# A fused RWKV and mixture-of-experts block: only the two chosen experts, and two loops made one stream

## The diff under test

The two best experts of each token are found for 4 units (a group) at a time. Every token's row (256 channels, its gate, padding) is written twice by an indirect DMA from GpSimd into a table in HBM that is sorted by expert, each expert's rows starting at a tile of 128; a group has 40 such tiles, and the table is filled with zeros beforehand. TensorE takes tiles in pairs: it transposes them, ScalarE and VectorE make the high and low part, TensorE loads the tile's expert number into a register and multiplies by that expert's weights alone, VectorE multiplies by the gate, and the result goes to a second table in HBM. Indirect DMAs that add in flight gather two rows for each token. The two loops become 11 unrolled steps of ten slots; each slot holds a tenth of a unit's channel mix, two to three steps behind the unit's recurrence, and a pair of expert tiles in 40 of the slots. The weights' raw copy is overwritten by their low part; squares move to GpSimd and several operations of the recurrence from GpSimd to VectorE.

```diff
--- before.py
+++ after.py
+G = 2
+GU = NU // G
+GT = GU * TU
+SLOTS = 2 * GT + E
+PAIRS = SLOTS // 2
+NP = G * PAIRS
+ROWS = SLOTS * P
+R = C + 4
+def item_of(step, slot):
+    if slot < 5:
+        return step - 3, 5 + slot
+    return step - 2, slot - 5
+HIDDEN_OF_ITEM = [0, 1, None, None, 2, 3, 4, 5, 6, 7]
+def pair_slots():
+    found = {}
+    first = [(s, i) for s in range(2, 5) for i in range(10) if s > 2 or i >= 5]
+    second = [(s, i) for s in range(5, 8) for i in range(10)]
+    for g, at in enumerate((first, second)):
+        for n in range(PAIRS):
+            found[at[n * len(at) // PAIRS]] = g * PAIRS + n
+    return found
...
+        xs = [nc.dram_tensor(f"xs{g}", (ROWS, R), f32, kind="Internal").ap() for g in range(G)]
+        ys = [nc.dram_tensor(f"ys{g}", (ROWS, C), f32, kind="Internal").ap() for g in range(G)]
...
+            def load_pair(p):
+                g, n = p // PAIRS, p % PAIRS
+                if n == 0:
+                    for u in range(g * GU, (g + 1) * GU):
+                        sp.wait_ge(scattered[u], 2 * TU * 16)
+                from_zero(sp, o_read, p - 1)
+                sp.dma_start(xsb[:, p % 2], xs[g][2 * n * P:2 * (n + 1) * P, :].rearrange(
+                    "(t p) r -> p t r", p=P)).then_inc(xs_loaded[p % 2], 16)
+            def store_pair(p):
+                g, n = p // PAIRS, p % PAIRS
+                sp.wait_ge(o_read, p + 1)
+                sp.dma_start(ys[g][2 * n * P:2 * (n + 1) * P, :].rearrange("(t p) c -> p t c", p=P),
+                             yo[:, p % 2, :].rearrange("p (t c) -> p t c", t=2)).then_inc(ys_stored[p % 2], 16)
...
-            def experts(u, f):
...
+            def moe_turn(p, s, i):
+                pe.wait_ge(xs_loaded[p % 2], 16 * (p // 2 + 1))
+                from_zero(pe, o_read, p)
+                if s < 4:
+                    pe.wait_ge(lg_ready, 7 if (s, i) < (3, 4) else NU)
+                    pe.wait_ge(pos_ready, 1 if (s, i) < (3, 8) else 2)
                 for k in range(KC):
+                    for t in range(2):
+                        at = k * 2 * P + t * P
+                        last = turn(moe_bank[:, at:at + P], xsb[:, p % 2, t, k * P:(k + 1) * P], ident)
+                last.then_inc(moeT_done, 1)
+            def moe_mix(p):
+                g, n = p // PAIRS, p % PAIRS
+                if n == 0:
+                    pe.wait_ge(te_ready, 2 * (g + 1))
                     pe.wait_ge(be_ready, 1)
+                pe.wait_ge(xs_hi_ready, p + 1)
+                pe.wait_ge(xs_lo_ready, p + 1)
+                for t in range(2):
+                    i = 2 * n + t
+                    e = pe.value_load(te[0:1, g, i:i + 1], min_val=0, max_val=E - 1)
+                    ps = moe_bank[:, t * C:(t + 1) * C]
+                    mul(ps, one_hot[:, g, i:i + 1].to_broadcast([2 * E, P]), be2[:, :], start=(t == 0), stop=False,
+                        skip_group_check=True)
+                    for k in range(KC):
+                        at = bass.ds(e * C + (WE0 + k * E * C), C)
+                        hi, lo = xs_hi[:, k, t * P:(t + 1) * P], xs_lo[:, k, t * P:(t + 1) * P]
+                        mul(ps, hi, w_hi[:, at], start=False, stop=False, skip_group_check=True)
+                        mul(ps, hi, w_lo[:, at], start=False, stop=False, skip_group_check=True)
+                        last = mul(ps, lo, w_hi[:, at], start=False, stop=(k == KC - 1), skip_group_check=True)
+                last.then_inc(o_done, 1)
+            def item(s, i):
+                w, m = item_of(s, i)
+                if 0 <= w < NU:
+                    if HIDDEN_OF_ITEM[m] is None:
+                        receptance(w, m)
+                    else:
+                        hidden(w, m)
+                if m >= 4:
+                    if 0 <= w < NU:
+                        values(w, HIDDEN_OF_ITEM[m] - 2)
+                elif m < 2 and 0 <= w - 1 < NU:
+                    values(w - 1, HB - 2 + m)
+            def step(s):
+                u, f, b = s, s + 1, s - 1
+                mix(s, 0)
+                if u < NU:
+                    project_kv(u, 0)
+                    if u <= 2:
+                        for i in range(1, 4):
+                            project_kv(u, i)
+                item(s, 0)
+                next_turn(s, 0)
+                mix(s, 1)
+                if 2 < u < NU:
+                    project_kv(u, 1)
+                if 0 <= b < NU:
+                    turn_y(b, (xx_own, xx_count(min(b + 1, NU - 1))))
+                item(s, 1)
...
+                next_turn(s, 4)
+                mix(s, 5)
+                item(s, 5)
+                next_turn(s, 5)
+                mix(s, 6)
+                if u < NU:
+                    project_r(u, 0)
+                item(s, 6)
+                next_turn(s, 6)
+                mix(s, 7)
+                item(s, 7)
+                if u < NU:
+                    project_r(u, 1)
...
+            def moe_hi(s, i):
+                p = following_pair(s, i)
+                if p is not None:
+                    act.wait_ge(moeT_done, p + 1)
+                    act_fn(xs_hi[:, :, :], moe_bank[:, :].rearrange("p (k n) -> p k n", k=KC),
+                           ACT.Copy).then_inc(xs_hi_ready, 1)
+            def item(s, i):
+                w, m = item_of(s, i)
+                if not 0 <= w < NU:
+                    return
+                j = HIDDEN_OF_ITEM[m]
+                act.wait_ge(kc_done, ITEMS * w + m + 1)
+                if j is None:
+                    from_zero(act, zr_ready, 2 * (w - 1) + m - 1)
+                    act_fn(rc[:, m - 2, :], kc_bank[m % 2][:, :], ACT.Sigmoid).then_inc(kc_read, 1)
+                    return
+                n = HB * w + j
+                from_zero(act, vv_done, n - 2)
+                act_fn(sq_raw(n), kc_bank[m % 2][:, :], ACT.Relu).then_inc(kc_read, 1)
+                act.wait_ge(kc_read, ITEMS * w + m + 1)
+                act_fn(sq_hi[:, n % 3, :], sq_raw(n), ACT.Square).then_inc(sq_hi_ready, 1)
...
-            def add_expert(u, par, i):
...
+            def moe_lo(s, i):
+                p = following_pair(s, i)
+                if p is not None:
+                    dve.wait_ge(xs_hi_ready, p + 1)
+                    tt(xs_lo[:, :, :], moe_bank[:, :].rearrange("p (k n) -> p k n", k=KC), xs_hi[:, :, :],
+                       ALU.subtract).then_inc(xs_lo_ready, 1)
+            def moe_out(s, i):
+                if (s, i) in PAIR_AT:
+                    p = PAIR_AT[s, i]
+                    dve.wait_ge(o_done, p + 1)
+                    from_zero(dve, ys_stored[p % 2], 16 * (p // 2))
+                    tt(yo[:, p % 2, :].rearrange("p (t c) -> p t c", t=2),
+                       moe_bank[:, :].rearrange("p (t c) -> p t c", t=2),
+                       xsb[:, p % 2, :, C:C + 1].to_broadcast([P, 2, C]), ALU.mult).then_inc(o_read, 1)
...
+            def square(s, i):
+                w, m = item_of(s, i)
+                if not 0 <= w < NU or HIDDEN_OF_ITEM[m] is None:
+                    return
+                n = HB * w + HIDDEN_OF_ITEM[m]
+                pool.wait_ge(sq_hi_ready, n + 1)
+                tt(sq_raw(n), sq_raw(n), sq_raw(n), ALU.mult).then_inc(sqf_ready, 1)
+            def scatter(u, n, t):
+                g, a = u // GU, (u % GU) * TU
+                if t == 0:
+                    pool.wait_ge(gate_set, 2 * GU * g + GU * n + u % GU + 1)
+                pool.indirect_dma_start(xs[g][:, :], bass.IndirectOffsetOnAxis(
+                    ap=posu[:, g, n, a + t:a + t + 1], axis=0), source(u, t), None).then_inc(scattered[u], 16)
+            def gather(u, n, t):
+                g, a = u // GU, (u % GU) * TU
+                if t == 0 and n == 0:
+                    for i in range(2):
+                        pool.wait_ge(ys_stored[i], 16 * PAIRS * (g + 1) // 2)
+                    if u not in GATHER_FIRST:
+                        pool.wait_ge(zr_ready, 2 * u + 2)
+                    pool.wait_ge(gathered[u], 16)
+                if t == 0 and n == 1:
+                    pool.wait_ge(gathered[u], 16 + TU * 16)
+                pool.indirect_dma_start(z[:, u, t, 0:C], None, ys[g][:, :], bass.IndirectOffsetOnAxis(
+                    ap=posu[:, g, n, a + t:a + t + 1], axis=0), compute_op=ALU.add).then_inc(gathered[u], 16)
+            def moves(s, i):
+                if s == 1 and 3 <= i <= 6:
+                    n, u = 0, i - 3
+                elif s == 1 and i >= 7:
+                    n, u = 1, i - 7
+                elif s == 2 and i == 0:
+                    n, u = 1, 3
+                elif s == 4 and i < 8:
+                    n, u = i // 4, 4 + i % 4
+                else:
+                    n = None
+                if n is not None:
+                    set_gates(u, n)
+                    for t in range(TU):
+                        scatter(u, n, t)
+                for u, n in GATHERS.get((s, i), ()):
+                    for t in range(TU):
```

(290 more changed lines are left out.)

1534 lines of the change are left out of this document (737 added, 797 removed), and 4 rows, old and new, of the table GATHERS.

## The program it belongs to

```python
xn = layernorm(x)
# time mix, then channel mix
h = ln(xn, ln1);  xxx = h + (h - shift(h)) * ts
k, v, r = xxx @ Wk.T, xxx @ Wv.T, sigmoid(xxx @ Wr.T)
x1 = xn + r * wkv(time_first, k, v)       # recurrence over the 1,024 tokens
h2 = ln(x1, ln2); xxx2 = h2 + (shift(h2) - h2) * ts
attn = x1 + sigmoid(xxx2 @ Wcr.T) * (relu(xxx2 @ Wck.T) ** 2 @ Wcv.T)   # hidden size 1024
# mixture of 8 experts (256 x 256), 2 chosen for each token
gates, idx = top_k(softmax(xn @ Wg + bg), 2); gates /= sum(gates)
ffn = sum over the two of gates * (xn @ We[idx] + be[idx])
out = x + attn + ffn
```

## Where the time went without the edit

| what | value |
|---|---|
| median of 3 runs | 597.4 us |
| span of the profiled execution | 594.8 us |
| busy, share of the span: PE / DVE / ACT / POOL | 88% / 73% / 51% / 41% |
| expert matmuls, L414 to L416 | 768, of 512 columns |
| adding up the experts, DVE L899 | 256 x 473 ns, 110.1 us busy |
| value matmuls of the channel mix, L507, L509, L510 | 768, of 256 columns |
| DMA | 14.07 MB, mean 24 GB/s |

### Its profile

One profiled execution on the slowest core, in us unless ns is written; L12 is line 12 of the kernel. 1 busy time (PEld: TensorE's weight loads), 2 busy tenths in 40 slices (PEclk: granted clock), 3 DMA queues, 4 the chain that ended last, 5 costly groups with the idle time before them and its releaser, 6 DMA issues.

```text
span 594.8 us, 8884 instructions
## 1 busy us (share of the span) xinstructions
PE 521.7 (88%) x2800; PEld 426.3 (72%) x2800; DVE 436.7 (73%) x1007; ACT 303.1 (51%) x425; POOL 245.9 (41%) x181
## 2 busy tenths in 40 slices
PE   1878787987977987988998987999999999999996
PEld 1656565865855865866766755788989889898985
DVE  2778999898979898998998798675363745546342
ACT  3756354664644664654565455264453544445351
POOL 5175674674664675665655624611010010101001
PEclk9889999999999999999999998899999999999999
DMA  8300100100100100100100000001010110000010
GB/s 311 120 2 0 35 3 0 37 0 1 35 2 0 36 0 1 35 1 0 35 1 0 0 2 0 1 1 37 1 37 0 36 37 0 35 0 35 0 36 35
DMA packets 9406, 14.07 MB, mean 24 GB/s; under 512 B 392, under 2 KB 8736, under 8 KB 8864
## 3 DMA queue, kind: packets, MB, share of 16 engines
q1 hardware_dynamic: 9376, 13.74, 6.5%
HBM read 9.55 MB, written 4.19 MB: 23 GB/s over the span
## 4 chain that ended last, share of the span: by engine, by line
PE 61%; DVE 18%; issue 12%; POOL 5%; ACT 3%; DMA 1%; DVEq 1%; POOLq 0%; ACTq 0%
PE bank L414 8%; PE bank L415 7%; PE bank L416 7%; PE bank L507 5%; PE bank L510 5%; PE bank L509 5%; PE bank L477 3%; PE bank L476 3%; DVE acc L899 3%; PE bank L475 3%; PE bank L310 2%; PE bank L312 2%; PE bank L311 2%; DVE w_hi L1074 1%; PE bank L492 1%
## 5 line engine op out<-in xcount | busy, mean ns | idle before, releaser
L899 DVE SCALAR_TENSOR_TENSOR acc<-bank,gate,acc 128x256 f32<-128x256 f32 x256 | 110.1, 473 | 23.4 <-PE bank L416 22.7
L414 PE MATMUL bank<-w_hi,xnT_hi 128*128 128x512 f32 x256 | 107.1, 419 | 19.2 <-DVE acc L899 19.2
L415 PE MATMUL bank<-w_lo,xnT_hi 128*128 128x512 f32 x256 | 102.6, 401 | 0.0
L416 PE MATMUL bank<-w_hi,xnT_lo 128*128 128x512 f32 x256 | 102.2, 399 | 0.0
L1234 POOL TENSOR_TENSOR keep<-keep,xn 128x512 f32 x16 | 20.4, 1296 | 180.9 <-DVE xn L1084 180.9
L724 ACT ACTIVATE acc<-bank 128x512 f32<-128x512 f32 x64 | 38.3, 598 | 81.4 <-PE bank L477 79.9
L414 PEld LDWEIGHTS bank<-w_hi,xnT_hi 128*128 128x128 f32 x256 | 49.0, 191 | 39.1 <-DVE acc L899 27.9
L507 PE MATMUL bank<-wcv_hi,w_hi 128*128 128x256 f32 x256 | 72.4, 283 | 4.5 <-DVE w_lo L1076 4.5
L1074 DVE CAST w_hi<-xb 128x512 fp32r<-128x512 f32 x64 | 31.3, 489 | 57.8 <-ACT xb L728 57.6
L510 PE MATMUL bank<-wcv_hi,w_lo 128*128 128x256 f32 x256 | 72.1, 282 | 0.0
L509 PE MATMUL bank<-wcv_lo,w_hi 128*128 128x256 f32 x256 | 71.8, 281 | 0.0
(11 more groups left out here) (154 smaller groups left out, 1209.6 us busy)
## 6 DMA issues: line engine op xcount, KB each, us to landing
xb<-x SPq DMA_DIRECT2D x8, 512.0 KB, 3.5
out<-keep SPq DMA_DIRECT2D x7, 512.0 KB, 2.8
keep<-weights SPq DMA_DIRECT2D x2, 1024.0 KB, 8.9
keep<-weights SPq DMA_DIRECT2D x1, 1272.0 KB, 12.5
keep<-weights SPq DMA_DIRECT2D x1, 1032.0 KB, 14.1
keep<-weights SPq DMA_DIRECT2D x1, 776.0 KB, 6.9
out<-keep SPq DMA_DIRECT2D x2, 256.0 KB, 2.1
vec<-vectors SPq DMA_DIRECT2D x1, 75.5 KB, 3.6
```

What stands on the lines that cost most here:

```text
L414: mul(ps[:, :], xnT_hi[:, k, ts], wh(col, 2 * C), start=(k == 0), stop=False)
L415: mul(ps[:, :], xnT_hi[:, k, ts], wl(col, 2 * C), start=False, stop=False)
L416: last = mul(ps[:, :], xnT_lo[:, k, ts], wh(col, 2 * C), start=False, stop=(k == KC - 1))
L899: stt(a, moe_bank[f % 3][:, n * C:(n + 1) * C], gate[:, t, 2 * q + n:2 * q + n + 1], a, ALU.mult, ALU.add).then_inc(moe_added, 1)
```

## Forecast, written ahead of the run

The prediction took TensorE to bound both loops. Its remaining work of 410 us plus idle of 72 (pairs), 60 (first steps), 20 (head) and 15 us (register loads, waits, tail) gave 577 us, range 530 to 640 us.

## Timing with the edit

The edit cost 58.9% of the run time.

The changed kernel takes 949.4 us (947.2 to 950.8, 4 runs) against 597.4 us: 1.589 times as long, 95% interval 1.585 to 1.593.

The account below looks back on a forecast made before the run.

Parts of the forecast that it names:

- TensorE alone bounds the kernel: Both loops before: TensorE busy 43.0 of 48 us in a loop-one unit, 52.0 of 53 us in loop two.
- named idle stretches: TensorE idle: 72 us before pairs, 60 us in steps 0 to mid-2, 20 us head, 15 us register loads, waits and tail.
- about 180 us of TensorE: Removed work: 768 expert matmuls of 512 columns, about 180 us of TensorE's time.
- TensorE's remaining work of 410 us: TensorE's own work after the change: pairs, channel mix 205 us, projections, logits and other transposes; some 90 us less.
- 410 - 69 - 21 + 60 + 20 + 15: Forecast terms: TensorE work 410, tile matmuls 69, pair transposes 21, idle in first steps 60, head 20, loads and tail 15 us.
- a pair makes TensorE wait about 1.8 us, 40 times, 72 us: Between a pair's transposes and products: high part 0.60 us, low part 0.68 us and handovers, 40 times.
- 72 + 69 + 21 = 162: Forecast cost of pairs in us: 72 waiting, 69 for 80 tiles of seven 256-column matmuls, 21 for 160 transposes.
- counter-case: Engines serve pairs late, 3 us a pair, and 128 indirect DMAs hold up squares, 20 us more: about 645 us.
- TensorE at full clock: Matmul prices taken at full clock: 0.24 us for 512 columns, about 0.12 us for 256, eight transposes 1.04 us.

## Review

### Why the prediction was wrong

577 us were predicted, and 949.4 us were measured. The direction was wrong, and the step that failed first is the one that began it: that TensorE alone bounds the kernel, so that the issue time of its matmuls can be subtracted in full and what is left of its work, with named idle stretches, is the new time. Taking out all of the experts' matmuls, about 180 us of TensorE, saved 42 us.

**The main cause.** The expert path in its new form costs 341 us and the old one cost 42 us. Measured: with neither the pairs' arithmetic nor the indirect DMAs the changed kernel takes 608.2 us, with both 949.4. The kernel before takes 557.4 us without its experts, and 599.1 beside it with them (one execution; the median is 597.4). These 299 us, and 51 us by which the stream without experts is slower than the two loops without experts, make up the whole difference of 350 us. The path is dear because it is a chain of handovers where the old one was work for one engine, most of which fitted into a time that the recurrence took anyway: table, transposes, high part, low part, register load, matmuls, gate, table, over four engines and DMAs, 40 times. TensorE idles 4.3 us in each before the pair's first matmul, 172.8 us in all.

| step, each added to the one above | us | adds |
|---|---|---|
| stream without the pairs' arithmetic and the indirect DMAs (routing, table loads and stores and gates stay) | 608.2 | |
| with the 128 indirect DMAs | 716.3 | 108 |
| with the pairs' transposes, high and low parts and one matmul a tile | 832.7 | 116 |
| with all seven matmuls a tile, expert numbers fixed | 905.8 | 73 |
| with the register loads: the changed kernel | 949.4 | 44 |

The order of the table matters: taken from the full kernel, the indirect DMAs are worth 55 us and not 108, as part of their time then passes while the engines wait for the pairs anyway. So the rows are what each step adds in this order, and not a price by itself.

**Point by point.**

- That about 180 us of TensorE are removed and come off the time. The matmuls did take that time, and they were on the path: in loop one about 178 of 300 us of the chain that ended last ran over TensorE. But a second chain stood close behind. With the matmuls and VectorE's 110 us of additions left out the old kernel fell by 42 us, from 42.8 to 38.0 us a unit of loop one, and the chain then ran over VectorE, GpSimd and ScalarE, with about 11 us on TensorE. The page before showed it in part: VectorE was busy for 73% of the span, and for 44.3 of 48 us in a unit of loop one, beside TensorE's 43.0.
- That the time is TensorE's remaining work of 410 us plus named idle stretches. Without pairs and indirect DMAs the same sum gives 410 - 69 - 21 + 60 + 20 + 15 = 415 us, and 608.2 us were measured. This is the largest error, 193 us. In that run TensorE is busy for 388 us of its 606, with work counted at 320, and idle for 218 us, where the sum had 95. Units follow each other every 61.8 us, although TensorE has some 40 us of work for a unit of both kinds: the step came out near the sum of recurrence and channel mix (38 us, and 26 us, an eighth of loop two) and not as the longer of the two. That their one fixed order on every engine lengthened each other's waits is my explanation; no run changed that order alone, and the expert path's gates and table traffic are in this step too.
- That a pair makes TensorE wait about 1.8 us, 40 times, 72 us. The trace shows 4.3 us, 172.8 us in all. I had the two conversions right (0.60 and 0.69 us) and left out that ScalarE and VectorE come late to them from their other slots, and that the register load stands between the low part and the matmuls (0.8 us; 0.15 us with the expert number fixed in the program). All of the pairs together cost 233 us where 72 + 69 + 21 = 162 were predicted. The same work with the transposes placed before other matmuls, and the two conversions right behind them, took 831.6 us: 118 us were the order alone.
- GpSimd's indirect DMAs stood in the prediction's counter-case only, at 20 us. They are worth 55 us taken from the full kernel and 108 us once the pairs are gone, and the sum had none of it. A scatter of 128 rows holds GpSimd for 1.03 us and an adding gather for 1.66 us, and 0.3 us pass between two; GpSimd also makes the squares and frees the tile of the receptance, for which ScalarE and then TensorE wait.
- TensorE at full clock was assumed throughout. The granted clock was 1.2 GHz and not 2.4 for 478 of 911 us recorded, and it came down behind idle stretches: in the first 200 us it is 0.66 with TensorE busy for 41%, in the old loop two it is 1.00 at 98%. TensorE is busy for 580 us of the 945 with work that I had counted at 410 us, and idle for 366 us where the sum had 167. Ten unused matmuls in 38 of the 40 gaps raised the clock from 0.75 to 0.82 and made the kernel 28 us faster, so part of this is the clock alone. The Trainium skill, in "TensorE: Matmul & The Clock Gate", Part 1, says that the throttled state is the default and that activity releases it; the trace agrees, down to the old loop one, whose clock falls from 1.00 to 0.71 when its experts are taken out.

The prediction's counter-case (engines serve the pairs late, DMAs hold up the squares) was priced at 645 us, on top of the same base. Its two mechanisms are there, each larger than its price (4.3 us a pair and not 3, 55 us for the DMAs and not 20), but the base was wrong too, and 949.4 us lie far beyond it.

What stays open: how the 51 us of the stream without experts divide between the filling steps, the 10.6 MB of zeros written to the tables, the gates and table traffic, the operations moved between engines and the order of its slots; how much of the 949 us the clock takes in all; and how much faster the old loop one without experts would be at full clock (it had 0.71), so how much of the 42 us is work saved and clock lost. No run took these apart.

### What to carry to other kernels

Before subtracting work from the engine that looks full, ask how far apart the repeated units follow and which chain would set that distance once the work is gone: taking work away earns little more than the distance to the second chain (42 of 180 us here), and can lower the clock of what is left. A sparse form that does under a third of the matmul work (480 of 256 columns for 768 of 512) must be priced by its handovers, conversions, register loads and descriptor time for every tile, and a transposed tile must be made well ahead of the matmul that needs it. Merging two loops need not overlap them (61.8 us a step here, against 64 us one after the other): compare the step with the sum of the two units, and not only with the busiest engine.

### What the runs showed of the hardware that was not expected

- A multiplication on GpSimd with one scalar took longer than one with a scalar and an addition, on the same source tile of 128x256: 1.37 us against 0.61 us. The groups of the kernel after:

```profile
L1303 POOL TENSOR_SCALAR nrm<-z,rho 128x256 f32<-128x256 f32 x32 | 41.8, 1370 | 0.2 <-POOL z L1293 0.2
...
L1293 POOL TENSOR_SCALAR z<-z,r,nb 128x256 f32<-128x256 f32 x32 | 19.0, 610 | 42.4 <-DVE nb L878 42.4
```

  It is the same in the run without pairs and indirect DMAs (1.40 us), so these are not the reason. The destination also differs, but in the kernel before a multiplication and addition into that destination, from another source, took 0.68 us on average. So neither this source nor this destination is slow by itself; that the missing addition makes it was not tried alone.

- An indirect DMA of 128 rows costs GpSimd 1.03 us to write and 1.66 us to gather with an addition, each time (groups of the kernel after):

```profile
L1373 POOL DMA_INDIRECT z<-ys,posu x64 | 106.5, 1664 | 17.5 <-issue 17.0
...
L1356 POOL DMA_INDIRECT xs<-z,posu x48 | 49.4, 1029 | 14.6 <-issue 11.0 <-POOL z L1350 3.6
```

  With 16 more that write from another tile they hold GpSimd for 172 us. The Trainium skill, in "DMA: Bandwidth & Descriptors", Anatomy of one DMA, calls descriptor generation "small, variable" within some 2 us of fixed time. If what holds GpSimd is that generation, which the profile does not split, the trace does not agree for these indirect DMAs: it is half of those 2 us and more, and every DMA pays it.
